# One weight transfer and one read value per tile in the second experts; three reloads a group in the first experts

### Which function is being tuned?

```python
logits = x @ router_w.T + expert_bias
scores = softmax(logits)
top_w, top_idx = top_k(scores, 4)
top_w = top_w / top_w.sum(-1, keepdims=True)
g = einsum('bsh,khe->bske', x, gate_proj)   # gate_proj, up_proj: 16 x 256 x 224
u = einsum('bsh,khe->bske', x, up_proj)
out = einsum('bske,keh->bskh', silu(g) * u, down_proj)   # down_proj: 16 x 224 x 256
y = sum over the 4 chosen experts of out * top_w
```

### What was edited?

First experts: after each group SP reloads three experts' weights and not four, so the 32 reloads are spread over 11 groups and not 8.

Second experts: up and down weights of an expert lie side by side in DRAM and in SBUF, 128 partitions x 1408 words (704 KB; the down part fills 112 of the partitions, the rest is padding), and one transfer brings them. SP reads only the tile's column, and takes the expert from it by a shift. The host lays out two more blocks than there are experts, for the columns past the last one. The vector engine picks a tile's weight and target ahead of its wait for the silu, with a wait of its own for the tile's rows.

```diff
-        self.transfers = [(self.up, up_dram), (self.down, down_dram)]
+        self.w = [s.sbuf(f"w{u}", [P, down_at + layer.chunks * D], F32) for u in U]
...
-    def load(self, sp, i, u):
-        at = bass.ds(i * self.layer.unroll + u, 1)
-        e = sp.value_load(self.tile_expert[0:1, at], min_val=0, max_val=self.layer.experts - 1)
-        for to, of in self.transfers:
-            sp.dma_start(to[u][:], of[bass.ds(e, 1)].rearrange("a p k n -> (a p) k n")).then_inc(self.loaded[u], 16)
+    def column(self, engine, i, u):
+        at = bass.ds(i * self.layer.unroll + u, 1)
+        return engine.value_load(self.tile_column[0:1, at], min_val=0, max_val=self.layer.columns + 2 * self.layer.unroll - 1)
+    def load(self, sp, column, u):
+        e = column >> (self.layer.lists.bit_length() - 1)
+        sp.dma_start(self.w[u][:], self.weights_dram[bass.ds(e, 1)].rearrange("a p n -> (a p) n")).then_inc(self.loaded[u], 16)
...
-                for e in range(EACH * g, EACH * (g + 1)):
-                    if e + ring.SLOTS < E:
-                        ring.load(sp, e + ring.SLOTS)
+                for e in range(ring.SLOTS + AGAIN * g, min(ring.SLOTS + AGAIN * (g + 1), E)):
+                    ring.load(sp, e)
...
             with sp.Fori(1, last + 1) as i:
                 for u in range(U):
+                    c = experts.column(sp, i, u)
                     sp.wait_ge(inner_ready, i * U + u - U + 1)
                     sp.sem_inc(sp_parted, 1)
-                    load_tile(i, u)
+                    load_tile(i, u, c)
                     sp.wait_ge(down_done, i * U + u - U + 1)
                     sp.sem_inc(sp_parted, 1)
-                    experts.load(sp, i, u)
+                    experts.load(sp, c, u)
...
-                pe.wait_ge(weights_loaded[u], (i + 1) * (16 * len(experts.transfers)))
+                pe.wait_ge(weights_loaded[u], i * 16 + 16)
...
+                dve.wait_ge(tile_loaded[u], i * 16 + 16)
                 nc.vector.tensor_copy(weight[u][:], tile_rows[u][:, bass.ds(e * 2 + D, 1)])
...
+                pick(i, u, free)
                 dve.wait_ge(silu_done, i * U + u + 1)
-                pick(i, u, free)
                 nc.vector.tensor_tensor(inner[u % 2][:], silu[u % 2][:], ps_up[u % 2][:, 1, :], ALU.mult).then_inc(inner_ready, 1)
```

More of the change, by code:

```diff
@@ L401, with __init__ @@
 class Experts:
-    def __init__(self, s, layer, up_dram, down_dram):
+    def __init__(self, s, layer, weights_dram):
         self.layer = layer
@@ L414, in __init__ @@
         self.groups_between = s.sbuf("groups_between", [1, 1], I32)
-        self.up = [s.sbuf(f"up_w{u}", [P, 2, 2 * layer.inter], F32) for u in U]
-        self.down = [s.sbuf(f"down_w{u}", [layer.width, layer.chunks, D], F32) for u in U]
-        self.transfers = [(self.up, up_dram), (self.down, down_dram)]
+        down_at = 4 * layer.inter
+        self.w = [s.sbuf(f"w{u}", [P, down_at + layer.chunks * D], F32) for u in U]
+        self.up = [w[:, 0:down_at].rearrange("p (k n) -> p k n", k=2) for w in self.w]
+        self.down = [w[0:layer.width, down_at:].rearrange("p (c n) -> p c n", c=layer.chunks) for w in self.w]
+        self.weights_dram = weights_dram
         self.loaded = [s.sem(f"weights_loaded{u}") for u in U]
         self.scattered = s.sem("scattered")
-    def load(self, sp, i, u):
+    def column(self, engine, i, u):
         at = bass.ds(i * self.layer.unroll + u, 1)
-        e = sp.value_load(self.tile_expert[0:1, at], min_val=0, max_val=self.layer.experts - 1)
-        for to, of in self.transfers:
-            sp.dma_start(to[u][:], of[bass.ds(e, 1)].rearrange("a p k n -> (a p) k n")).then_inc(self.loaded[u], 16)
[L428 to L433, removed]
+        return engine.value_load(self.tile_column[0:1, at], min_val=0, max_val=self.layer.columns + 2 * self.layer.unroll - 1)
+    def load(self, sp, column, u):
+        e = column >> (self.layer.lists.bit_length() - 1)
+        sp.dma_start(self.w[u][:], self.weights_dram[bass.ds(e, 1)].rearrange("a p n -> (a p) n")).then_inc(self.loaded[u], 16)
 class MergeInputs:
@@ L1083, in held_phase @@
 def held_phase(nc, block, joined, consts, held, held_dram, ring, rows_out):
-    E, RING, OUTS, INNERS, BEFORE = LAYER0.experts, 4, 8, 8, 56
+    E, RING, OUTS, INNERS, BEFORE, AGAIN = LAYER0.experts, 4, 8, 8, 56, 3
     of_expert = held_dram[0:E * TOKENS].rearrange("(e r) n -> e r n", e=E)
@@ L1602, in _, with load_tile @@
         def _(sp):
-            def load_tile(i, u):
-                c = sp.value_load(experts.tile_column[0:1, bass.ds(i * U + u, 1)], min_val=0, max_val=layer.columns + 2 * U - 1)
+            def load_tile(i, u, c):
                 sp.wait_ge(cleared[u], i * 16 + 16)
@@ L1614, in _ @@
             last = groups(sp)
+            columns = [experts.column(sp, 0, u) for u in range(U)]
             for u in range(2):
-                experts.load(sp, 0, u)
+                experts.load(sp, columns[u], u)
             sp.wait_ge(experts.scattered, 16 * layer.chosen * B)
             for u in range(U):
-                load_tile(0, u)
+                load_tile(0, u, columns[u])
             sp.wait_ge(tile_loaded[1], 16)
             for u in range(2, U):
-                experts.load(sp, 0, u)
+                experts.load(sp, columns[u], u)
             with sp.Fori(1, last + 1) as i:
                 for u in range(U):
+                    c = experts.column(sp, i, u)
                     sp.wait_ge(inner_ready, i * U + u - U + 1)
                     sp.sem_inc(sp_parted, 1)
-                    load_tile(i, u)
+                    load_tile(i, u, c)
                     sp.wait_ge(down_done, i * U + u - U + 1)
                     sp.sem_inc(sp_parted, 1)
-                    experts.load(sp, i, u)
+                    experts.load(sp, c, u)
             for u in range(U):
@@ L1927, in two_layers @@
                merge_biases, gate0, weights0,
-               gate1, gate1_bias, up1, down1, out):
+               gate1, gate1_bias, weights1, out):
     def scratch(name, shape, dtype=F32):
@@ L1955, in two_layers @@
         with ExitStack() as expert_stack:
-            experts = Experts(Space(nc, expert_stack, "e1_", joined), LAYER1, up1, down1)
+            experts = Experts(Space(nc, expert_stack, "e1_", joined), LAYER1, weights1)
             second_inputs = SecondInputs(Space(nc, expert_stack, "f_", joined), ctx, ctx_turned, gate1, gate1_bias)
@@ L1989, in gates @@
         return w.T.reshape(2, P, -1).transpose(1, 0, 2)
+    E1, W1, UP1 = LAYER1.experts, LAYER1.width, 4 * LAYER1.inter
+    past = (LAYER1.columns + 2 * LAYER1.unroll - 1) // LAYER1.lists + 2
+    weights1 = np.zeros((past, P, UP1 + LAYER1.chunks * D), np.float32)
     up1 = np.concatenate([L1_ffn_gate_proj, L1_ffn_up_proj], axis=2)
+    weights1[0:E1, :, 0:UP1] = up1.reshape(E1, 2, P, -1).transpose(0, 2, 1, 3).reshape(E1, P, UP1)
+    weights1[0:E1, 0:W1, UP1:] = L1_ffn_down_proj.reshape(E1, LAYER1.chunks, W1, D).transpose(0, 2, 1, 3).reshape(E1, W1, -1)
     return {
@@ L2007, in laid_out @@
         "gate1_bias": np.broadcast_to(L1_ffn_expert_bias, (P, LAYER1.experts)),
-        "up1": by_contraction(up1),
-        "down1": L1_ffn_down_proj.reshape(LAYER1.experts, LAYER1.chunks, LAYER1.width, D).transpose(0, 2, 1, 3),
+        "weights1": weights1,
     }
```

### What did one profiled run look like?

The page is one execution under the profiler, slowest core; times in us unless marked ns, Lnnn a source line. Parts: engine busy times, 40 slices in busy tenths (PEclk is TensorE's granted clock), DMA queues, the critical chain, the costliest instruction groups (busy, mean ns, idle before and its releaser), DMA issues.

```text
span 762.8 us, 12322 instructions
## 1 busy us (share of the span) xinstructions
PE 506.1 (66%) x3519; PEld 377.7 (50%) x3519; DVE 378.6 (50%) x1235; ACT 224.9 (29%) x578; POOL 351.0 (46%) x476
## 2 busy tenths in 40 slices
PE   1725986878867323998879951677618878777760
PEld 1611543434432113977668840555517767666750
DVE  8955555877773530443334425888522222222226
ACT  0550353555555101332223311344302111211210
POOL 9483111445544550554455460144465545455530
PEclk9975888998996655999999975677859999999995
DMA  5199997644665796799974328611247767787837
GB/s 166 45 191 309 310 279 212 176 153 135 204 206 184 256 416 191 235 341 323 302 263 165 92 93 306 270 56 63 78 145 227 247 225 252 227 249 248 282 128 275
DMA packets 88291, 162.57 MB, mean 213 GB/s; under 512 B 13742, under 2 KB 58814, under 8 KB 86448
## 3 DMA queue, kind: packets, MB, share of 16 engines
q1 hardware_dynamic: 62208, 104.83, 43.1%
q0 software_dynamic: 13968, 32.29, 11.6%
q10 hardware_dynamic: 12064, 24.84, 11.1%
HBM read 103.56 MB, written 66.78 MB: 223 GB/s over the span
## 4 chain that ended last, share of the span: by engine, by line
PE 17%; DMA 14%; issue 12%; SPq 8%; DVE 5%; POOL 1%; another core or an unknown queue 1%; POOLq 1%; ACT 1%; DVEq 1%
DMA hd_side<-held 5%; PE hd_ps_up L1216 5%; DMA listed<-sc_empty,sc_index 2%; DMA sc_tile_rows<-listed 2%; PE hd_ps_out L1222 2%; DMA rows<-hd_side_out,hd_side_target 2%; SPq L426 2%; SPq L424 2%; DMA sc_rows<-rows 2%; PE sc_ps L1697 2%; PE hd_ps_x L1194 1%; PE sc_ps L1759 1%; SPq L1604 1%; PE sc_ps L1709 1%
## 5 line engine op out<-in xcount | busy, mean ns | idle before, releaser
L990 DVE TENSOR_REDUCE at_top<-at_ps_top 128x2 f32<-128x512 f32 x128 | 83.3, 683 | 59.6 <-PE at_ps_top L901 54.3
L1363 POOL DMA_INDIRECT rows<-hd_out,hd_rows x64 | 62.4, 975 | 72.9 <-DVE hd_out L1314 45.9
L1062 ACT ACTIVATE at_prob<-at_ps_score 128x512 f32<-128x512 f32 x128 | 72.3, 594 | 53.7 <-PE at_ps_score L919 42.4
L1759 PEld LDWEIGHTS sc_ps<-sc_t_turned,e_up_w 128*112 128x112 f32 x672 | 82.2, 183 | 5.7 <-issue 3.0
L1216 PE MATMUL hd_ps_up<-hd_x_turned,e_arena 128*128 128x160 f32 x512 | 84.9, 310 | 0.0
L1759 PE MATMUL sc_ps<-sc_t_turned,e_up_w 128*112 128x128 f32 x672 | 83.6, 279 | 1.9 <-DMA e_down_w<-in_down 1.8
L1216 PEld LDWEIGHTS hd_ps_up<-hd_x_turned,e_arena 128*128 128x128 f32 x512 | 78.3, 197 | 8.9 <-issue 6.2
L685 POOL DMA_INDIRECT held<-e_extended,e_address x64 | 63.1, 986 | 33.7 <-issue 18.9
L901 PE MATMUL at_ps_top<-e_arena 96*128 96x256 bf16 x256 | 58.0, 316 | 25.2 <-PEq L107 21.3
L1660 POOL DMA_INDIRECT rows<-sc_out,sc_target x42 | 41.3, 982 | 67.9 <-DVE sc_out L1903 61.7
L1351 DVE TENSOR_TENSOR hd_inner<-hd_silu,hd_ps_up 128x160 f32<-128x160 f32 x64 | 20.6, 321 | 92.1 <-ACT hd_silu L1301 62.0
(11 more groups left out here) (266 smaller groups left out, 930.5 us busy)
## 6 DMA issues: line engine op xcount, KB each, us to landing
e_arena<-in_weights SPq DMA_DIRECT2D x52, 384.0 KB
e_up_w<-in_up SPq DMA_DIRECT2D x42, 448.0 KB
held<-e_empty ACTq DMA_DIRECT2D x16, 960.0 KB, 5.7
hd_rows<-held SPq DMA_DIRECT2D x15, 768.0 KB
e_down_w<-in_down SPq DMA_DIRECT2D x42, 224.0 KB
sc_rows<-rows SPq DMA_DIRECT2D x8, 1024.0 KB, 13.7
sc_tile_rows<-listed SPq DMA_DIRECT2D x42, 144.0 KB
parts<-op_parts SPq DMA_DIRECT2D x8, 576.0 KB
```

What stands on the lines that cost most here:

```text
L990: nc.vector.reduce_max(top[:, 2 * h:2 * h + 2], ps_top[at % TOPS][:], AX_X).then_inc(top_found, 1)
L1062: nc.scalar.activation(prob[at % RING][:], ps_score[at % SCORES][:], ACT.Exp, scale=scale).then_inc(prob_ready, 1)
L1363: nc.gpsimd.indirect_dma_start(rows_out, to, out_ap, None, bounds_check=TOKENS * LAYER0.chosen - 1, oob_is_err=False).then_inc(semaphore, 16)
L1759: op = nc.tensor.matmul(ps_up[u % 2][:, part, c * P:(c + 1) * P], up_w[u][:, k, at:at + W], t_turned[u % 2][:, k, :], start=k == 0, stop=k ...
```

### What were the times without the change?

| | |
|---|---|
| median of 3 runs | 764.34 us |
| the profiled execution, its own time | 764.58 us |
| its span in the trace | 762.8 us |
| TensorE busy | 506.1 us (66%) |
| VectorE, ScalarE, GpSimd busy | 378.6, 224.9, 351.0 us |
| mean rate of the DMA engines over the span | 213 GB/s |
| weight loads of the second experts | 42 x 448.0 KB and 42 x 224.0 KB |
| row loads of the second experts | 42 x 144.0 KB |
| share of the chain that ended last: PE, DMA, issue, SP's sequencer | 17%, 14%, 12%, 8% |

### Did it help?

The kernel now needs 3.2% less time.

The changed kernel took 741.0 us (median of 4 runs, 738.09 to 743.98) against 764.57 us before; the ratio is 0.9681, 95% interval 0.964 to 0.9721. It is faster by 24 us.

A forecast was written before the change was run, and what follows sets the result against it. The prediction took SP's sequencer to bound the second experts' loop, and a queue full during reloads to delay the first experts. It summed 764.3 - 14 (loop) - 5 (reloads) = 745 us, range 731 to 756 us.

The forecast's parts named there:

- That SP's sequencer is the bound of the loop: Second experts' loop: SP issues row loads late; TensorE stands 42.1 us for rows, DMA engines busy only 0.74.
- the slow turn of 5.3 us: Second experts' loop: one SP turn, row issue to row issue, read as 5.3 us; the 36 loop tiles average 4.0 us.
- The rival reading: Second experts: SP late only because row loads stand behind weights; one larger transfer lengthens waits, about 770 us; slower, chance 0.05.
- What SP's turn loses: Second experts: expert's read (two 0.69 us pieces) and one weight issue (0.71 us) go; SP needs under 3 us a tile.
- The new pace of 3.6 us a tile, 14 us less: Second experts' loop: TensorE 3.2 us, DMA 3.1 us, neither fully hidden, so 3.6 us; 36 x 0.4 = 14 us less.
- Nothing for the earlier pick: Second experts: the vector engine's earlier pick shortens silu to `inner`, but TensorE hardly waits on that; given nothing.
- 5 us from the reloads: First experts: eight 384 KB loads, 9.6 us, move from full to empty stretch; half, 5 us, returns as fewer row waits.
- The strongest way to a slower end: Larger transfer with 1.3 MB padding lengthens waits; later reloads delay rows of groups 8 to 10; about 770 us; slower, chance 0.05.
- The sum of 745 us: Whole kernel: 764.3 us less 14 us in the second experts and 5 us in the first gives 745 us.

### Why was the prediction right, and where one of its terms was not?

The main cause of the measured 24 us: in the second experts SP's own instructions took about as long as a tile, so it issued the loads of the next tile's rows late, and TensorE stood 31.2 us ahead of its transposes within 35 tiles, 29.3 of them for the rows' loads. With that work cut, the wait is 3.0 us and SP waits for TensorE instead. With SP's part alone put back the kernel took 751.7 us against 741.0, so this part is worth 10.7 us; the rest is the reloads of the first experts, 5 to 10 us, and the vector engine's earlier pick, 3.8 to 4.8 us.

- **That SP's sequencer is the bound of the loop.** Right, and shown without touching a transfer: with only the read of the expert put back, at the same bytes and packets, the kernel took 746.8 us (its interval overlaps that of the changed kernel a little), TensorE stood 12.9 us ahead of its transposes (11.1 for the rows' loads, none in the changed kernel), and SP waited for no matmul at all. Two of the lines it was read from were taken for more than they say: of the 42.1 us of waits for rows, 11.2 are the wait for the very first tile, outside the loop; and the slow turn of 5.3 us was counted from a register operation at 600.98 us, the rows' own issue came at 601.69, so from issue to issue it took 4.55 us. The rival reading, that the rows were late in a busy queue and a larger transfer would make it worse, is not borne out: the DMA share over the 35 tiles rose from 0.78 to 0.87 and the kernel got quicker.
- **What SP's turn loses.** That SP would need under 3 us a tile came out: 3.56 us less 24.3 us of waits over the loop's 36 tiles leaves 2.9. But the forecast counted the expert's read and one of the two weight issues as equal savings of time. (The 0.71 us that it took for a weight issue is a register move; the issue behind it took 0.01 us in that turn, and 0.33 in the median.) They aren't: both lower the same turn, and only what lies above TensorE's pace counts. With the read left out and two transfers kept the kernel took 740.07 us, with the transfer merged and the read kept 746.8 us. Dropping the read was enough; merging on top of it brought nothing measurable. The Trainium skill, in "Perfetto Trace Analysis", section "What 'DMA-bound' means", has a kernel bound by the issuing engine's sequencer when that track is solid DMA slices, and says that large descriptors are what matter then. Here SP was the bound with a track far from solid: three issues, with medians of 0.27, 0.33 and 0.33 us, are about 1 us of a 4.0 us turn, the rest being register loads, address arithmetic, semaphore instructions and the time between them; and the larger pieces brought nothing (741.0 us with one transfer, 740.07 with two).
- **The new pace of 3.6 us a tile, 14 us less.** A hit: 3.56 us, 16.1 us less over 35 tiles, and both limits came out too: TensorE was busy 3.2 us a tile and the DMA engines 0.87 of 3.56, 3.1 us. But the 0.4 us between 3.2 and 3.6 stood for TensorE and the DMA engines not hiding each other, worked out from no row, and that it fits is in part luck: of TensorE's 14.4 us of idle time 8.9 are the wait for `inner`, to which the forecast gave nothing, and with the pick left late a tile took 3.72 us. Nor is the whole step SP's: with SP's part back a tile took 3.86 us, and 3.99 with the pick late as well. The first six tiles, which the sum left out, gave 4.5 us more. They took 15.3 to 16.1 us in every trace in which SP reads their columns ahead of its wait for the scattered lists, also with the expert's read or the two transfers back, and 19.7 to 20.4 us in the three in which it doesn't; so neither leaving out the read nor merging is needed for these 4.5 us.
- **Nothing for the earlier pick.** This step failed. It was read from the kernel before, where the down matmuls waited for `inner` 0.8 us in that stretch. That was so because TensorE was held up at the rows, before it could get to `inner`. With the pick early throughout, the wait ahead of the transposes was 27.6 us with SP's part back, 12.9 with the expert's read, 8.0 with two transfers and 3.0 in the changed kernel, and the wait for `inner` beside it 0.0, 5.3, 9.3 and 8.9. Once the rows are early, the next wait in line is this one: with the pick alone put back the kernel took 745.83 us against 741.0, with 15.5 us of waits for `inner` against 8.9. A wait that is short behind a bigger wait says nothing of its length once the bigger one is gone.
- **5 us from the reloads.** Right in mechanism: TensorE's waits for the token rows in the first experts fell from 12.2 to 3.6 us, and were 10.8 with four reloads a group again. In size it is at or above the 5. From first to last down matmul the first experts took 151.5 us with four reloads, 141.0 to 144.7 with three (151.3 before): 7 to 10 us, most or all of the 9.6 us of transfer time that was moved, and not half of it. By the medians of the whole kernel it is 5.0 us (746.04 against 741.0), with intervals that overlap. With SP's part and the pick both put back, what was left of the change, the reloads and the weights' new place in memory, was worth 9.7 us (755.5 against 765.17). The new place alone was not run, so how these 9.7 us split stays open.
- **The strongest way to a slower end**, 770 us by 1.3 MB of padding and by later rows in groups 8 to 10: didn't happen. With two transfers a tile, which carry no padding, the kernel took the same time (740.07 us), and the first experts got shorter as a whole.

The sum of 745 us was 4 us too high. The two traces, 26.5 us apart where the medians are 24, split it so: 14 us stood for the loop's 16.1 and the first six tiles' 4.5, and 5 for 9.2, less 3.3 us that the rest of the span lost.

### What carries over to other kernels?

Where a loop's transfers depend on values read at run time, add up the issuing engine's turn from its own instructions, register reads and address arithmetic included, and compare it with the compute engine's time for a tile; a DMA share well under 1 (0.78 here) beside waits for data, and an issuing engine that itself hardly ever waits (0.6 us in the whole loop here), are the signs. Savings on such an engine count only down to the next bound: take the cheapest that gets it under, and expect the next one to be worth nothing. When the first wait of a loop is taken away, shorten at once what the second in line depends on, even if its wait looks like nothing in the trace.

### What was not expected of the hardware?

SP's instructions come in two paces. These are instructions of the lines that read the expert and issue the row loads in the kernel before, duration ns as least/median/most:

```profile
L424 SPq TENSOR_LOAD <-e_tile_expert x42: 3/269/707, 560.9 to 726.7; - x42
L424 SPq FUSED_REGOPS  x42: 6/152/707, 561.3 to 727.0; - x42
...
L424 SPq ALU_OP  x36: 3/37/700, 585.8 to 726.7; - x36
```

```profile
L1606 SPq DMA_DIRECT2D sc_tile_rows<-listed x42: 3/268/702, 568.0 to 726.1; - x42
```

A plain register operation of 37 ns as a rule takes 0.7 us at some places, as does nearly everything around it. In the chain of work that ended last in the kernel before, this comes in stretches of several instructions, here from 611 to 615 us (start us, us, what; most pieces of 0.02 us or less are left out):

```profile
610.59 0.44 SPq L1604
611.07 0.02 issue
611.08 0.68 SPq L1606
611.76 0.70 issue
612.46 0.02 issue
612.50 0.69 issue
613.19 0.70 SPq L424
613.91 0.71 SPq L424
614.62 0.70 issue
```

So an instruction on SP costs anything from a few nanoseconds to 0.7 us, and the slow turn that the forecast was read from, at 601 to 606 us, holds such a stretch. The issues of the transfers in that turn (start us, us, what):

```profile
601.69 0.00 SPq L1606 DMA_DIRECT2D sc_tile_rows<-listed  x1
603.91 0.01 SPq L426 DMA_DIRECT2D e_up_w<-in_up  x1
605.35 0.00 SPq L426 DMA_DIRECT2D e_down_w<-in_down  x1
606.24 0.34 SPq L1606 DMA_DIRECT2D sc_tile_rows<-listed  x1
```

What causes the slow pace no run here tells.

The Trainium skill, "Runtime: NRT & Kernel Launch", section "Instruction fetch mechanics", gives about 200 ns a register for the TENSOR_LOAD that the runtime puts in; the kernel's own, from a table in SBUF, has a median of 269 ns here. Open is also why, with SP's part put back, a tile took 3.99 us with the pick late and 3.86 with it early, although SP was seen to wait 2.3 us or less inside the loop in either. And in the changed kernel ScalarE waits for its silu 47.0 us in 10 waits, up to 7.8 us each, with a releaser that the profile doesn't name; whether the next gain lies there was not tried.
